# Aggregating the layer norm output, with node weights and bias applied to the aggregate, in a graph layer with mixture of experts

**Trace summary.** The page is one execution under the profiler, slowest core; times in us unless marked ns, Lnnn a source line. Parts: engine busy times, 40 slices in busy tenths (PEclk is TensorE's granted clock), DMA queues, the critical chain, the costliest instruction groups (busy, mean ns, idle before and its releaser), DMA issues.

```text
span 468.8 us, 8059 instructions
## 1 busy us (share of the span) xinstructions
PE 409.6 (87%) x2112; PEld 283.1 (60%) x2112; DVE 239.3 (51%) x1081; ACT 143.6 (31%) x379; POOL 191.3 (41%) x198
## 2 busy tenths in 40 slices
PE   3799999999999999999999657999998988879620
PEld 2455444444444544445587535999997878869610
DVE  6572136436365362663676873465564454439521
ACT  3222220131201312012122221466564545526400
POOL 1000000004716024060244412577777777777771
PEclk9899999999999999999999955899999999989955
DMA  7999999999989889788822993799999999935333
GB/s 216 411 380 425 424 371 421 384 383 358 347 322 310 287 298 336 292 303 289 291 103 58 379 352 92 229 333 366 365 363 337 307 305 289 271 103 154 106 91 112
DMA packets 69646, 135.54 MB, mean 289 GB/s; under 512 B 8555, under 2 KB 41863, under 8 KB 60400
## 3 DMA queue, kind: packets, MB, share of 16 engines
q1 hardware_dynamic: 46576, 118.18, 70.7%
q10 hardware_dynamic: 16896, 8.52, 6.9%
q0 software_dynamic: 6144, 8.50, 5.1%
HBM read 116.06 MB, written 23.27 MB: 297 GB/s over the span
## 4 chain that ended last, share of the span: by engine, by line
PE 67%; DMA 12%; DVE 7%; issue 6%; POOL 5%; SPq 2%; POOLq 0%; ACT 0%; DVEq 0%
PE acc L716 35%; DMA pair_out<-h_sb,y_to 8%; PE bank L848 7%; PE bank L858 7%; PE acc L736 6%; POOL pair_out L338 4%; PE acc L813 3%; PE bank L841 2%; PE bank L759 2%; DMA adj_sb<-adj_t 2%; DMA adj_sb<-pair_out 1%; SPq L228 1%; PE bank L729 1%; PE bank L753 1%; PE bank L747 1%
## 5 line engine op out<-in xcount | busy, mean ns | idle before, releaser
L716 PE MATMUL acc<-adj_sb,h_sb 128*128 128x512 f32 x384 | 169.7, 594 | 0.0
L329 POOL DMA_INDIRECT dispatched_rows<-rows_sb,slot_of x64 | 63.7, 995 | 218.5 <-DMA dispatched_rows<-zeros 107.4
L338 POOL DMA_INDIRECT pair_out<-h_sb,y_to x128 | 125.3, 979 | 49.3 <-issue 26.3
L716 PEld LDWEIGHTS acc<-adj_sb,h_sb 128*128 128x128 f32 x384 | 71.1, 190 | 80.4 <-issue 80.4
L684 DVE TENSOR_SCALAR h_sb<-bank,xb 128x128 f32<-128x128 f32 x128 | 44.8, 350 | 43.8 <-PE bank L858 42.0
L415 ACT ACTIVATE hid_t<-bank,adj_sb 128x128 f32<-128x128 f32 x120 | 37.5, 363 | 30.0 <-PE bank L848 28.1
L848 PE MATMUL bank<-xb_t,adj_sb 128*128 128x128 f32 x240 | 37.1, 277 | 1.7 <-DVE xb_t L657 1.4
L657 DVE COPY xb_t<-bank 128x128 f32<-128x128 f32 x128 | 36.2, 283 | 4.7 <-PE bank L841 4.3
L841 PE MATMUL bank<-cst,xb 128*128 128x128 f32 x128 | 35.6, 280 | 1.8 <-DMA xb<-dispatched_rows 1.8
L858 PE MATMUL bank<-adj_sb,hid_t 128*128 128x128 f32 x240 | 37.0, 277 | 0.0
L736 PE MATMUL acc<-adj_sb,h_sb 128*128 128x512 f32 x64 | 33.3, 618 | 2.7 <-DMA adj_sb<-adj_t 2.7
(11 more groups left out here) (125 smaller groups left out, 487.0 us busy)
## 6 DMA issues: line engine op xcount, KB each, us to landing
adj_sb<-adj_t SPq DMA_DIRECT2D x56, 1024.0 KB, 8.0
adj_sb<-w_experts SPq DMA_DIRECT2D x60, 257.0 KB, 4.5
wb<-w_experts SPq DMA_DIRECT2D x40, 257.0 KB, 4.5
dispatched_rows<-zeros SPq DMA_DIRECT2D x8, 1040.0 KB, 11.1
xb<-dispatched_rows ACTq DMA_DIRECT2D x32, 260.0 KB
adj_sb<-adj_tail SPq DMA_DIRECT2D x8, 1024.0 KB, 5.5
zeros<-w_experts SPq DMA_DIRECT2D x16, 257.0 KB, 4.4
adj_sb<-pair_out SPq DMA_DIRECT2D x16, 256.0 KB, 3.4
```

The source lines that it names most:

```text
L329: pool.indirect_dma_start(out=rows_dram[:, :], out_offset=bass.IndirectOffsetOnAxis(ap=slot_of[:, k, t:t + 1], axis=0), in_=rows_sb[:, k, ...
L338: pool.indirect_dma_start(out=pair_out[:, :], out_offset=bass.IndirectOffsetOnAxis(ap=y_to[:, m:m + 1], axis=0), in_=y_sb[:, m, :], in_off ...
L716: last = pe.matmul(bank_acc[:, :], h_sb[:, c, :], adj_sb[:, s, i, :], start=(c == 0), stop=(c == TILES - 1))
```

**Starting point.**

| what | value |
|---|---|
| time, median of three runs | 469.32 us (468.24 to 470.55) |
| span of the profiled execution | 468.8 us |
| TensorE busy | 409.6 us (87%) |
| VectorE busy | 239.3 us (51%) |
| GpSimd busy | 191.3 us (41%) |
| TensorE clock granted, mean of 15 to 20 us, and of each stretch from 20 to 262 us | 0.66, 1.00 |
| adjacency loads | 56 + 8 of 1024 KB |
| writes of zeros | 8 of 1040 KB |

**Reference program.**

```python
# x: 4096 x 128, adj: 4096 x 4096, all float32
def layernorm(x): return (x - mean(x)) / sqrt(var(x) + 1e-5)      # along the 128 features

h = layernorm(x) @ W.T + b                # node weights, 128 x 128
x = x + adj @ h                           # aggregation
z = layernorm(x)
logits = z @ Wr + br                      # 64 experts
top, idx = top_k(logits, 2); gates = softmax(top)
out = x + sum over the 2 chosen e: gate * (relu(z @ W1[e] + b1[e]) @ W2[e] + b2[e])
```

**Modification.** The layer norm output goes into the aggregation directly. Its 127 first features are stored, and the 128th column of `h_sb` is set to 1 (a normalised row sums to zero, so the 128th feature is minus the sum of the others). The turning back of the aggregate becomes a matmul with `w_mix`: rows 0 to 126 are the rows of W.T less its last row, and row 127 is b. On the DMA queue, loads of x groups and of chunk 0's adjacency slots alternate, with constants and weights behind them.

```diff
             for g in range(SLOTS):
                 sp.dma_start(x_sb[:, g * GROUP:(g + 1) * GROUP, :], xv[...]).then_inc(x_in[g], 16)
-                if g == 0:
-                    sp.dma_start(cst[:, :], consts).then_inc(consts_in, 16)
-                if g == 1:
-                    sp.dma_start(wt[:, :], w_t)...
-                    sp.dma_start(b_bc[:, :], b...)...
-            for s in range(SLOTS):
-                sp.dma_start(adj_sb[:, s, :, :], adj_t[0, :, s * CPS:(s + 1) * CPS, :]).then_inc(adj_in[s], 16)
+                sp.dma_start(adj_sb[:, g, :, :], adj_t[0, :, g * CPS:(g + 1) * CPS, :]).then_inc(adj_in[g], 16)
+            sp.dma_start(cst[:, :], consts).then_inc(consts_in, 16)
+            sp.dma_start(wb_t[:, :], w_b).then_inc(gnn_w_in, 16)
+            sp.dma_start(w_sub[:, :], w_last).then_inc(gnn_w_in, 16)
...
+            dve.memset(h_sb[:, :, F:D], 1.0)                 # F = 127
...
-                    dve.tensor_scalar(h_sb[:, c, :], x_sb[:, c, :], h_mv[:, c, 0:1], h_rstd[:, c:c + 1],
-                                      ALU.subtract, ALU.mult).then_inc(xn_ready, 1)
+                    dve.tensor_scalar(h_sb[:, c, 0:F], x_sb[:, c, 0:F], h_mv[:, c, 0:1], h_rstd[:, c:c + 1],
+                                      ALU.subtract, ALU.mult).then_inc(h_ready, 1)
...
-            def finish_h(g):
-                ...                                           # h_sb = h_ps + b_bc
+            for g in range(TILES // GROUP):
+                normalise(g)
+            small_work()
+            dve.wait_ge(gnn_w_in, 32)
+            dve.tensor_tensor(w_mix[:, :], wb_t[:, :], w_sub[:, :], ALU.subtract)
+            from_consts()
...
+            for t in range(TILES):
+                pe.wait_ge(h_ready, t + 1)
+                if t % CPS == 0:
+                    pe.wait_ge(adj_in[t // CPS], 16)
+                last = pe.matmul(acc[0][:, :], h_sb[:, t, :], adj_sb[:, t // CPS, t % CPS, :], start=(t == 0), stop=(t == TILES - 1))
+                if t % CPS == CPS - 1:
+                    last.then_inc(adj_used, 1)
             pe.wait_ge(consts_in, 16)
-            for c in range(TILES + G_LAG):
-                ...                                           # transpose, projection and aggregation, interleaved
...
             def back(j, tiles):
                 pe.wait_ge(agg_copied, j + 1)
                 for q in range(tiles):
-                    last = pe.transpose(agg_ps[:, q * P:(q + 1) * P], agg_t[:, q * P:(q + 1) * P], ident)
+                    last = pe.matmul(agg_ps[:, q * D:(q + 1) * D], agg_t[:, q * P:(q + 1) * P], w_mix[:, :], start=True, stop=True)
```

More of the change, by code:

```diff
@@ L35 @@
 GROUP = 4
-N_AHEAD = 2
-G_LAG = 2 * GROUP
+F = D - 1
 BLOCKS = (N * K + E * (P - 1)) // P + 1
@@ L67, with gnn_moe @@
 assert BLOCKS == 128 and BLOCKS % TURN == 0 and TURNS == LATE
-def gnn_moe(nc, x, adj_t, adj_tail, w_t, b, w_router, b_router, w_experts, b2, consts, out):
+def gnn_moe(nc, x, adj_t, adj_tail, w_b, w_last, w_router, b_router, w_experts, b2, consts, out):
     F32, BF16 = mybir.dt.float32, mybir.dt.bfloat16
@@ L97, in gnn_moe @@
         early_root = sb("early_root", [P, 1])
-        wt = sb("wt", [P, D])
-        b_bc = sb("b_bc", [P, D])
+        wb_t = sb("wb_t", [P, D])
+        w_sub = sb("w_sub", [P, D])
+        w_mix = sb("w_mix", [P, D])
         wr = sb("wr", [P, E])
@@ L107, in gnn_moe @@
         adj_sb = sb("adj_sb", [P, SLOTS, CPS, CHUNK])
-        xn_t = sb("xn_t", [P, 2, P])
         h_stats = sb("h_stats", [P, TILES, 6])
@@ L190, in gnn_moe @@
         agg_ps, xlnt_ps, logit_ps, rank_ps, expert_ps = bank[0:5]
-        h_ps = bank[4:6]
         combt_ps, bias_banks = acc[0], (acc[1], bank[5])
@@ L199, in gnn_moe @@
         b2_zeroed, zeros_set, rows_zeroed = sem("b2_zeroed"), sem("zeros_set"), sem("rows_zeroed")
-        h_step, h_var, h_sqrt, xn_ready = sem("h_step"), sem("h_var"), sem("h_sqrt"), sem("xn_ready")
-        xnt_done, xnt_copied, h_done, h_ready = sem("xnt_done"), sem("xnt_copied"), sem("h_done"), sem("h_ready")
+        h_step, h_var, h_sqrt, h_ready = sem("h_step"), sem("h_var"), sem("h_sqrt"), sem("h_ready")
         agg_copied, agg_back = sem("agg_copied"), sem("agg_back")
@@ L226, in _ @@
             xv = x.rearrange("(t p) d -> p t d", p=P)
-            for g in range(TILES // GROUP):
+            assert TILES // GROUP == SLOTS and CPS == GROUP
+            for g in range(SLOTS):
                 sp.dma_start(x_sb[:, g * GROUP:(g + 1) * GROUP, :], xv[:, g * GROUP:(g + 1) * GROUP, :]).then_inc(x_in[g], 16)
-                if g == 0:
-                    sp.dma_start(cst[:, :], consts).then_inc(consts_in, 16)
-                if g == 1:
-                    sp.dma_start(wt[:, :], w_t).then_inc(gnn_w_in, 16)
-                    sp.dma_start(b_bc[:, :], b.rearrange("(o d) -> o d", o=1).to_broadcast([P, D])).then_inc(gnn_w_in, 16)
-            for s in range(SLOTS):
-                sp.dma_start(adj_sb[:, s, :, :], adj_t[0, :, s * CPS:(s + 1) * CPS, :]).then_inc(adj_in[s], 16)
+                sp.dma_start(adj_sb[:, g, :, :], adj_t[0, :, g * CPS:(g + 1) * CPS, :]).then_inc(adj_in[g], 16)
+            sp.dma_start(cst[:, :], consts).then_inc(consts_in, 16)
+            sp.dma_start(wb_t[:, :], w_b).then_inc(gnn_w_in, 16)
+            sp.dma_start(w_sub[:, :], w_last).then_inc(gnn_w_in, 16)
             sp.dma_start(wr[:, :], w_router).then_inc(router_w_in, 16)
@@ L351, in _ @@
             act.activation(early_root[:, :], eps[:, :], ACT.Sqrt)
-            for g in range(N_AHEAD):
+            for g in range(TILES // GROUP):
                 root(g)
[L354 to L360, removed]
             def chunk(j, par, first, tiles):
@@ L455, in normalise @@
                 last.then_inc(h_var, 1)
-                if g == 0:
-                    small_work()
                 dve.wait_ge(h_sqrt, g + 1)
@@ L717, in accumulate @@
                 last.then_inc(adj_used, 1)
-            pe.wait_ge(consts_in, 16)
-            for c in range(TILES + G_LAG):
[L722 to L741, removed]
+            for t in range(TILES):
[5 more added lines that the diff above has]
+                    last.then_inc(adj_used, 1)
+            pe.wait_ge(consts_in, 16)
             def back(j, tiles):
@@ L912 @@
     b1 = np.asarray(L0_ffn_b1).reshape(E, HID // P, P).transpose(0, 2, 1)
+    w_t = np.asarray(L0_gnn_W).T
+    w_b = np.concatenate([w_t[:F], np.asarray(L0_gnn_b)[None]], axis=0)
+    w_last = np.concatenate([np.repeat(w_t[F:], F, axis=0), np.zeros((1, D), np.float32)], axis=0)
     consts = np.zeros((P, C_COLS), np.float32)
@@ L919 @@
     ins = {
-        "x": x, "adj_t": adj_t, "adj_tail": adj_tail, "w_t": np.asarray(L0_gnn_W).T, "b": L0_gnn_b, "w_router": L0_ffn_Wr,
+        "x": x, "adj_t": adj_t, "adj_tail": adj_tail, "w_b": w_b, "w_last": w_last, "w_router": L0_ffn_Wr,
         "b_router": L0_ffn_br, "w_experts": np.concatenate([w1, w2, b1], axis=2), "b2": L0_ffn_b2, "consts": consts,
```

**Estimate beforehand.** The prediction took TensorE as the bound until the last routing; -17 us in chunk 0, +1 us of waits and +3 us of projections gave -13 us, so 456.5 us, with a range of 451.5 to 462 us.

**After the run.** The edit saved 2.6% of the run time.

| | before | after |
|---|---|---|
| time, median of four runs | 469.4 us (468.24 to 470.55) | 457.27 us (456.08 to 458.85) |
| ratio to before, 95% interval | | 0.974 (0.971 to 0.977) |
| profiled execution: time, span | span 468.8 us | 457.96 us, span 455.9 us |
| aggregation starts | 16.10 us | 8.45 us |
| chunk 0 ends | 53.76 us | 38.03 us |

A forecast was written before the change was run, and what follows sets the result against it.

The forecast's parts named there:

- That TensorE is the bound and shifts everything behind it: Until the last routing, TensorE's matmuls follow without a gap, so its work in the first chunk shifts everything behind.
- That VectorE does not pace, and that the loads nearly do,: Start: VectorE needs 2.9 us per group, under TensorE's 3.44 us per slot; DMA needs about 1.05 + 2.5 us.
- slow first matmuls: At the start of chunk 0, TensorE's first matmuls take 1.87 us for 0.86, costing about 2 us.
- Chunk 0 near 37 us, 17 us earlier: Slot 0 lands at 7.5 us, 32 x 0.86 us and about 2 us follow; chunk 0 ends 17 us earlier.
- About 1 us of waits for data in chunks 1 to 3: Eight writes of zeros, about 3.5 us each, put a three-write chunk's DMA slightly over TensorE's 29.7 us: about 1 us lost.
- The projections of the aggregates, 3 us: Turning back: 8 x 0.11 us replaces 0.44 us of transposes in seven full chunks and two halves, 3 us more.
- The sum: Whole kernel: -17 us from chunk 0, +1 us of waits, +3 us of projections, -13 us in all.
- The way to slower: Slot waits keep TensorE at 1.87 us per matmul through chunk 0, ending at 67 us; time about 486 us; slower 0.03.

**Why the prediction was right, and where its terms missed.**

The main cause of the measured 12.1 us is that chunk 0 ended 15.7 us earlier (38.03 us for 53.76), in two nearly equal parts. Its first matmul came 7.65 us earlier, because the first adjacency slot was loaded from 1.22 us on and no longer, from 8.72 us, behind all of x, constants, weights and bias. And the chunk itself took 8.08 us less, because the 24 transposes and 25 projections that had run between its matmuls (8.1 us at 0.11 and 0.22 us) were gone from TensorE's sequence; the others had run before 16.10 us. About 2.7 us were given back by the projection of the aggregates in chunks 1 to 6, and the stretch behind moved forward with its length unchanged within 0.1 us.

**Which part did it.** Neither part alone gives this. With all of x loaded first, constants and weights behind the adjacency, and the new arithmetic, the time was 463.41 us against 470.26 us, 6.9 us faster; the aggregation started at 13.28 us, so alternating x with the slots is worth 4.8 us of the earlier start and the later place of constants and weights the other 2.8 us. With the loads alternating and the old arithmetic, it was 472.09 us, 1.8 us slower. The two effects add to -5 us; the change gave -12.1 us. The reason stands in the traces: the old pipeline aggregated its first tile only after three groups of x had been normalised and the first projected, so a late third group (landing at 15.0 us) held it although the first slot had landed at 9.2 us. Without the projection, one normalised group and one slot suffice.

**That TensorE is the bound and shifts everything behind it** held. It showed no idle time between 8.45 and 220 us, and the stretch from the end of chunk 6 to the end of the span was 236.67 us before and 236.77 us after.

**That VectorE does not pace, and that the loads nearly do,** held: VectorE normalised the first group by about 6.5 us, before the first slot had landed, and chunk 0 ran without a gap. From the second on, groups of x landed 3.4 us apart (9.14 to 29.46 us), as fast as TensorE uses a slot. By an estimate from issue times, times to landing and 3.44 us a slot, the third to eighth slot landed 2.2 to 2.5 us before their use, little more than the 2.1 us that the slow first matmuls had cost.

**Chunk 0 near 37 us, 17 us earlier** was 1 us too good (1.3 us in the gain, which was rounded up from 16.8 us). The slot landed at about 8.3 us, not at 7.5 us. The 29.58 us that followed are the 64 records at 0.43 us (27.5 us) and 2.1 us of slow first matmuls, as forecast.

**About 1 us of waits for data in chunks 1 to 3** is the step that failed; the trace shows none. The prediction read dips of the data rate as the price of writing zeros, 3.5 us for each, and from it 30.5 us of DMA in a chunk. The packets in the trace before show otherwise: the first dip (31 to 33 us) falls on small loads of weights and biases, the dip at 62 to 66 us on slow packets of the adjacency, and neither holds any zeros. The zeros' packets took 0.315 us in both traces, which makes 2.5 us for a write of 1.065 MB over 16 DMA engines. At the 424 GB/s of the trace after, a chunk with three of them (8.4 + 3.2 MB) takes 27.4 us, less than TensorE's 30.2 us. Why the adjacency's packets slow down in some stretches stays open. The Trainium skill, "DMA: Bandwidth & Descriptors", section "Measured (HBM→SBUF, 128 partitions, SWDGE, issued from GpSimd)", states 425 GB/s for 16 MB by a core streaming alone; the trace agrees, with 409 to 435 GB/s in slices from 31 to 125 us, though these loads are issued from SyncE and some of the traffic is writes.

**The projections of the aggregates, 3 us** was right in mechanism, but its own terms (0.44 us more in each of seven chunks, half of that in two half chunks) add to 3.5 us. Measured are 0.89 us for 0.44 us each, 2.7 us in chunks 1 to 6, and 0.1 us for the whole stretch behind. Doing the projections twice cost 6.4 us more by the medians and 5.6 us by the gains over the kernel before, against 7.1 us if all of it lay on the path.

**The sum**, -13 us, met -12.9 us of span partly by luck, because the misses cancel: 1.3 us too much gain in chunk 0, against 1 us too much in waits and 0.2 us too much for the projections and all behind them.

**The way to slower**, TensorE kept at the slow pace through chunk 0, did not come: the pace rose after about 4 us of matmuls, and TensorE had no idle time behind it.

**What to carry to other kernels.**

Before pricing a new load order, find in the trace what the first consumer needs besides that load; an earlier slot was worth nothing while the pipeline still needed three groups of x, and 4.5 us or more once it needed one. A dip in the data rate does not name the transfer that pays for it; look at the sizes of the packets in the dip before you price one. Work moved from a start-up stage to every chunk comes back at its full length where TensorE has no gaps, so compare 32 tiles of it with the number of chunks.

**What the runs showed of the hardware that had not been expected.**

TensorE's first 4 us ran at half pace while the granted clock in the records read 1.00 (the 2.4 GHz level). In the timeline of the changed kernel, weight loads (one for each matmul record) are 0.86 us apart and then 0.43 us:

```profile
11.14 0.34 PEld L701 LDWEIGHTS acc<-adj_sb,h_sb 128*128 128x128 f32 x1 [0.52 <-issue]
...
11.99 0.32 PEld L701 LDWEIGHTS acc<-adj_sb,h_sb 128*128 128x128 f32 x1 [0.52 <-issue]
...
12.55 0.19 PEld L701 LDWEIGHTS acc<-adj_sb,h_sb 128*128 128x128 f32 x1 [0.24 <-issue]
12.98 0.19 PEld L701 LDWEIGHTS acc<-adj_sb,h_sb 128*128 128x128 f32 x1 [0.24 <-issue]
```

Windows of the same stretch (granted clock, DMA share and GB/s last):

```profile
11.00:12.00 1.00, 1.00 (x3) 0.34 (x2) 1.00 (x4) 0.00 (x0) 0.00 (x0) 1.00 0.99 399
12.00:12.50 0.50, 0.50 (x2) 0.31 (x1) 0.12 (x1) 0.00 (x0) 0.00 (x0) 1.00 0.92 317
12.50:14.00 1.50, 1.50 (x5) 0.73 (x4) 1.25 (x8) 0.08 (x1) 0.00 (x0) 1.00 1.14 398
```

The engine had been idle since the kernel's start. In the kernel before, the same half pace from 17 to 19 us, after 2.7 us of idling, did show as a granted clock of 0.50, the 1.2 GHz level, in the same kind of windows:

```profile
17.00:18.00 1.00, 1.00 (x4) 0.38 (x3) 0.00 (x0) 0.00 (x0) 0.00 (x0) 0.50 1.07 451
18.00:19.00 1.00, 1.00 (x4) 0.75 (x4) 0.34 (x1) 0.27 (x1) 0.00 (x0) 0.50 0.97 410
```

Other starts agree. In the kernel before, transposes took 0.42 us each until 12.1 us and 0.27 us at 19.9 us, with a record of 1.00 from 8 to 12.5 us. With the loads alternating and the old arithmetic, TensorE worked from 11.74 us with one gap of 1.3 us, and its first aggregation matmul, at 19.03 us, still took 1.73 us and the next 0.86 us, with a record of 1.00 from 11 to 22 us. So at the start of these executions the spacing of instructions tells the pace, and the granted clock does not. The Trainium skill, "TensorE: Matmul & The Clock Gate", section "Seeing it yourself", warns that records of the clock gate have been seen to be unreliable; this trace agrees, with 0.86 us beside a granted 1.00.
